# Macaron layer on 8 cores: where group 0 of the second feed-forward is split, and how the last down products and stores are cut

## The edit

- The up weights of group 0 are split inside the slots: W3's high part by ScalarE in slot 20 and its low part by VectorE in slot 21, W1's in slots 23 and 25. Before, ScalarE made both high parts after the last `y_high`, and GpSimd the low parts. W3's raw block now lies in the free half of `xn`, W1's in the other half of the key space, so both loads and those of group 1's W1 and group 0's W2 are issued under other waits.
- `AHEAD` is 6 instead of 5: one more small step of the first tile's layernorm stands ahead of the second tile's residual. The first count of idle products is 10 instead of 13.
- The last group's down products are cut in column halves: 24 products of 256 columns in four banks (`LAST`), each half with its own add and its own store.
- A tile of 128 bytes in each partition (`lead`) lies ahead of all others, so all of them lie 128 bytes further on.

```diff
+        sb("lead", [P, 32])
@@ second_feed_forward
+        LAST = [(t, slice(D // 2 * i, D // 2 * (i + 1)), (down, gate)[i][t]) for t in range(tiles) for i in range(2)]
-            for t in range(tiles):
-                sp.wait_ge(added, (NG - 1) * tiles + t + 1)
-                sp.dma_start(out[:, t, :], sh.x[:, t, :]).then_inc(stored, 16)
-            sp.wait_ge(stored, 16 * tiles)
+            for i, (t, cols, psum) in enumerate(LAST):
+                sp.wait_ge(added, (NG - 1) * tiles + i + 1)
+                sp.dma_start(out[:, t, cols], sh.x[:, t, cols]).then_inc(stored, 16)
+            sp.wait_ge(stored, 16 * len(LAST))
+            def last_downs():
+                n = NG - 1
+                s = n % 2
+                hi, lo = w_hi[n % 2][2], w_lo[n % 2][2]
+                pe.wait_ge(down_lo, n + 1)
+                pe.wait_ge(lo_done, HT * n + HT)
+                for t, half, psum in LAST:
+                    if half.start == 0:
+                        pe.wait_ge(added, tiles * n - tiles + t + 1)
+                    cols = slice(t * P, (t + 1) * P)
+                    for h in range(HT):
+                        nc.tensor.matmul(psum[:, half], hid_hi[:, s, h, cols], hi[:, h, half],
+                                         start=(h == 0), stop=False)
+                        nc.tensor.matmul(psum[:, half], hid_hi[:, s, h, cols], lo[:, h, half], start=False, stop=False)
+                        last = nc.tensor.matmul(psum[:, half], hid_lo[:, s, h, cols], hi[:, h, half],
+                                                start=False, stop=(h == HT - 1))
+                    last.then_inc(down_done, 1)
-            downs(NG - 1)
+            last_downs()
-            for t in range(tiles):
-                add(NG - 1, t)
+            for i, (t, cols, psum) in enumerate(LAST):
+                dve.wait_ge(down_done, tiles * (NG - 1) + i + 1)
+                dve.wait_ge(added, tiles * (NG - 2) + t + 1)
+                xt = sh.x[:, t, cols]
+                nc.vector.tensor_tensor(xt, xt, psum[:, cols], ALU.add).then_inc(added, 1)
@@ mixing
-    IDLE_PRODUCTS = (13, 5, 4)
+    IDLE_PRODUCTS = (10, 5, 4)
+    GROUP0_HI_AT = {END - 7: 1, END - 4: 0}
+    GROUP0_LO_AT = {END - 6: 1, END - 2: 0}
-        kh = [kh_space[:, HIST * i:HIST * (i + 1)] for i in range(2)]
-        group0 = [(sh.raw[:, 2 + m, :].rearrange("p (k c) -> p k c", c=GH), hi, lo)
-                  for m, (hi, lo) in enumerate(sh.group0_split()[:2])]
+        kh = [kh_space[:, HIST * (1 - i):HIST * (2 - i)] for i in range(2)]
+        group0_raw = (sh.raw[:, 3, :].rearrange("p (k c) -> p k c", c=GH),
+                      xn[:, 2:4, :].rearrange("p n (i c) -> p (n i) c", c=GH))
+        group0 = [(group0_raw[m], hi, lo) for m, (hi, lo) in enumerate(sh.group0_split()[:2])]
@@ mixing, sync
+            sp.wait_ge(row_done, NT - OT)
+            sp.dma_start(group0[1][0], w3g[0]).then_inc(group_loaded[1], 16)
+            sp.wait_ge(kt_done, 2 * NPAIR - 2)
+            sp.dma_start(group0[0][0], w1g[0]).then_inc(group_loaded[0], 16)
+            sp.wait_ge(group_lo, 2)
+            sp.dma_start(sh.group_raw(1)[0], w1g[1]).then_inc(next_loaded[0][1], 16)
             sp.wait_ge(kt_done, 2 * NPAIR)
-            for m, src in enumerate((w1g, w3g)):
-                sp.dma_start(group0[m][0], src[0]).then_inc(group_loaded[m], 16)
+            sp.dma_start(sh.group_raw(0)[2], w2p[0]).then_inc(next_loaded[2][0], 16)
             sp.wait_ge(state_done, U)
             for m in (1, 2):
                 sp.dma_start(sh.group_raw(1)[m], (w1g, w3g, w2p)[m][1]).then_inc(next_loaded[m][1], 16)
-            sp.wait_ge(group_lo, 2)
-            sp.dma_start(sh.group_raw(1)[0], w1g[1]).then_inc(next_loaded[0][1], 16)
-            sp.dma_start(sh.group_raw(0)[2], w2p[0]).then_inc(next_loaded[2][0], 16)
@@ mixing, gpsimd
-            for m, (raw, hi, lo) in enumerate(group0):
-                pool.wait_ge(group_hi, m + 1)
-                nc.gpsimd.tensor_tensor(lo, raw, hi, ALU.subtract).then_inc(group_lo, 1)
@@ mixing, scalar
+                if s in GROUP0_HI_AT:
+                    raw, hi, lo = group0[GROUP0_HI_AT[s]]
+                    act.wait_ge(group_loaded[GROUP0_HI_AT[s]], 16)
+                    nc.scalar.activation(hi, raw, ACT.Copy).then_inc(group_hi, 1)
...
-            for m, (raw, hi, lo) in enumerate(group0):
-                act.wait_ge(group_loaded[m], 16)
-                nc.scalar.activation(hi, raw, ACT.Copy).then_inc(group_hi, 1)
@@ mixing, vector
+                if s in GROUP0_LO_AT:
+                    raw, hi, lo = group0[GROUP0_LO_AT[s]]
+                    dve.wait_ge(group_hi, 2 - GROUP0_LO_AT[s])
+                    nc.vector.tensor_tensor(lo, raw, hi, ALU.subtract).then_inc(group_lo, 1)
...
-            AHEAD = 5
+            AHEAD = 6
```

## The computation

```python
x = x + 0.5 * ffn(layernorm(x), W1, W2, W3)
x = x + attn(layernorm(x), Wx, Ww, bw, Wk, Wv, Wr, Wout, gamma, beta)
x = x + 0.5 * ffn(layernorm(x), W1, W2, W3)

def ffn(x, W1, W2, W3):                  # D = 512, H = 2048
    hidden = silu(x @ W1.T) * (x @ W3.T)
    return fwht(hidden) @ W2.T           # Walsh-Hadamard transform along H

def attn(x, ...):                        # linear attention with a decay, 8 heads of 64
    w = sigmoid(xn @ Wx @ Ww + bw); k = xn @ Wk; v = xn @ Wv; r = sigmoid(xn @ Wr)
    # state = (1 - w_t) * state + k_t v_t ; y_t = r_t . state
    return y @ Wout
```

## Where the time went without the edit

| what | value |
|---|---|
| time, median of 3 runs | 492.36 us (491.61 to 492.61) |
| the profiled execution | 491.89 us, span of its slowest core 490.1 us |
| PE busy, share of the span | 476.5 us (97%) |
| DVE, ACT, POOL busy | 59%, 34%, 21% |
| chain that ended last | PE 93%, DVE 3%, ACT 1%, issue 1%, DMA 1% |
| last mixing slot's work on PE begins | 398.04 us |
| first product of the second feed-forward (L950) | 420.06 us |
| last down product (L970) | begins at 486.52 us, 0.39 us |
| DVE product 128x256 f32 (L1030), timeline | 0.42 us |
| ACT copy and DVE subtraction of 128x1024 f32 (L1007, L1045), timeline | 1.06 and 1.23 us |
| PE: 12 down products of 512 columns (L968 to L970), first begins to last begins | 483.80 - 481.31 = 2.49 us for 11 |
| PE: 12 up products of 256 columns (L950 to L952), first begins to next set begins | 477.07 - 475.66 = 1.41 us |

### Its profile

One profiled execution on the slowest core, in us unless ns is written; L12 is line 12 of the kernel. 1 busy time (PEld: TensorE's weight loads), 2 busy tenths in 40 slices (PEclk: granted clock), 3 DMA queues, 4 the chain that ended last, 5 costly groups with the idle time before them and its releaser, 6 DMA issues.

```text
span 490.1 us, 6480 instructions; the slowest of 8 cores (488.0 to 490.1 us)
## 1 busy us (share of the span) xinstructions
PE 476.5 (97%) x2566; PEld 399.7 (82%) x2566; DVE 291.4 (59%) x460; ACT 167.2 (34%) x255; POOL 100.7 (21%) x43
## 2 busy tenths in 40 slices
PE   5799999999999999999999999999999999999997
PEld 2368888888888888888888888988898887899996
DVE  2469898987552524352443589986585106587563
ACT  1372264435711221132213412433213222665540
POOL 0000000000730123061235332000000003475740
PEclk9799999999999999999999999999999999999999
DMA  8995016152472112020062022000000024557821
GB/s 219 326 285 168 0 36 202 45 192 66 135 190 84 37 49 86 1 83 3 1 171 88 1 86 60 1 1 1 1 0 1 1 86 122 180 162 228 200 58 43
DMA packets 27437, 45.30 MB, mean 92 GB/s; under 512 B 1552, under 2 KB 16144, under 8 KB 27152
## 3 DMA queue, kind: packets, MB, share of 16 engines
q1 hardware_dynamic: 27408, 44.90, 30.7%
HBM read 39.13 MB, written 5.77 MB: 92 GB/s over the span
## 4 chain that ended last, share of the span: by engine, by line
PE 93%; DVE 3%; ACT 1%; issue 1%; DMA 1%; SPq 0%; DVEq 0%; ACTq 0%
PE mix_pj L1233 9%; PE ffn_gate L486 6%; PE ffn_down L521 6%; PE ffn_gate L487 6%; PE ffn_down L522 6%; PE ffn_lin L487 6%; PE ffn_down L523 6%; PE ffn_gate L488 6%; PE ffn_lin L488 6%; PE ffn_lin L486 6%; PE mix_row L1233 5%; PE ffn_down L462 4%; PE mix_lv L1309 3%; PE ffn_gate L950 2%; PE ffn_lin L950 2%; PE ffn_gate L951 2%
## 5 line engine op out<-in xcount | busy, mean ns | idle before, releaser
L724 DVE TENSOR_TENSOR x<-x,ffn_down 128x512 f32<-128x512 f32 x64 | 43.4, 686 | 28.2 <-PE ffn_down L523 28.2
L705 DVE TENSOR_TENSOR ffn_hid<-ffn_silu,ffn_lin 128x512 f32<-128x512 f32 x32 | 22.0, 686 | 59.8 <-PE ffn_lin L488 53.6
L1233 PE MATMUL mix_pj<-xt,mix_w 128*128 128x256 f32 (+1 forms) x336 | 55.4, 318 | 0.0
L1233 PEld LDWEIGHTS mix_pj<-xt,mix_w 128*128 128x128 f32 x336 | 46.9, 189 | 3.9
L684 DVE TENSOR_TENSOR early<-early 128x1024 f32<-128x1024 f32 x32 | 38.7, 1219 | 0.5
L435 POOL TENSOR_TENSOR wb<-raw,wb 128x1024 fp32r<-128x1024 f32 x4 | 11.2, 2811 | 130.7 <-ACT wb L567 130.7
L587 ACT ACTIVATE ffn_silu<-ffn_gate 128x512 f32<-128x512 f32 x32 | 18.9, 591 | 54.0 <-PE ffn_gate L488 53.9
L462 PE MATMUL ffn_down<-early 128*128 128x512 f32 x32 | 19.7, 778 | 9.0 <-ACT early L628 4.6
L1226 POOL TENSOR_TENSOR wb<-raw,wb 128x1024 fp32r<-128x1024 f32 x2 | 4.8, 2398 | 102.8 <-ACT wb L1527 102.8
L486 PE MATMUL ffn_gate<-xt,wb 128*128 128x512 f32 x64 | 25.0, 391 | 0.2 <-DVE xt L196 0.2
L486 PE MATMUL ffn_gate<-xt,ffn_wb 128*128 128x512 f32 x64 | 25.0, 390 | 0.0
(11 more groups left out here) (208 smaller groups left out, 1193.0 us busy)
## 6 DMA issues: line engine op xcount, KB each, us to landing
raw<-in_w1g SPq DMA_DIRECT2D x16, 512.0 KB, 5.2
raw<-in_w3g SPq DMA_DIRECT2D x16, 512.0 KB, 6.4
raw<-w2p SPq DMA_DIRECT2D x14, 512.0 KB, 6.1
early<-in_w2t SPq DMA_DIRECT2D x4, 1024.0 KB, 9.8
w2p<-ffn_wb_f SPq DMA_DIRECT2D x8, 384.0 KB, 5.9
early<-in_wxt SPq DMA_DIRECT2D x4, 256.0 KB, 6.8
early<-in_ww SPq DMA_DIRECT2D x4, 256.0 KB, 7.3
x<-in_x SPq DMA_DIRECT2D x4, 256.0 KB, 6.8
```

The costliest lines, as they stand in the source:

```text
L705: nc.vector.tensor_tensor(hid[:, h, :], silu[:, h, :], lin[h][:, :], ALU.mult).then_inc(hid_done, 1)
L724: nc.vector.tensor_tensor(xt, xt, down[t][:, :], ALU.add).then_inc(added, 1)
L1233: last = nc.tensor.matmul(psum, lhs[a][:, kk, lcols], rhs[e][:, kk, rcols], start=(i == 0), stop=(i == len(steps) - 1))
```

## A guess before measuring

TensorE, busy for 97% of the span, was taken to bound the kernel; 492.36 - 0.43 (gap) - 0.52 (tail) = 491.4 us, 0.19% less, with a range of 490.5 to 492.3 us.

## Measured

New time over old: 0.9978, so close to no change.

The changed kernel takes 491.2 us (median of 6 runs, 490.13 to 491.31) beside 492.1 us for the kernel before (8 runs, 491.61 to 492.61); runs of both kernels in which cores had a clearly lower clock are left out of these numbers. The medians differ by 0.9 us. The measured ratio is 0.9978, with a 95% interval of 0.9968 to 0.9989: faster by 0.22%, or about 1.1 us, and the interval (0.11% to 0.32%) lies clear of no change. The profiled execution has a span of 489.5 us on its slowest core, where that of before had 490.1 us.

The account below looks back on a forecast made before the run.

Parts of the forecast that it names:

- GpSimd's subtraction held VectorE: Gap before the first up product: a tiny layernorm step takes 0.95 us instead of 0.19; removing the subtraction saves 0.43 us.
- the start of the second residual: Between output projection and first up product: residual should begin at about 412.75 instead of 413.18 us, 0.43 us less.
- The sixth small step ahead: Ahead of the second residual: fits into the wait there, costs nothing and gives next to nothing.
- The splits of the weights inside the mixing: Slots where ScalarE and VectorE idle: a 1.06 us copy and a 1.23 us subtraction fit, nothing added.
- The rival, a late load of W1: Last slots: copy and subtraction delay evacuations, TensorE waits 2.3 us, giving 493.7 us; slower by over 0.2% had chance 0.08.
- The tail: Behind the last down product: shorter add and store, less the cost of narrower products, together put at 0.52 us less.
- The last add: Tail: 0.69 us on 512 columns becomes about 0.42 us on 256, 0.27 us less.
- The last store: Tail: carries 128 KB instead of 256 KB, which took 2.1 us to land; estimated 0.35 us less.
- The halves on TensorE: Tail: 24 products of 256 columns cost 2.82 us where 12 of 512 cost 2.72, 0.1 us more.
- The 128 bytes ahead of all tiles: The lead ahead of all tiles: taken as nothing, since no row prices it.

## Afterwards

### Why the prediction was right

It named two places in which the kernel could get shorter, 0.43 us between the output projection and the second feed-forward and 0.52 us behind the first of the last products, and forecast 491.4 us. Measured were 491.2 us, with 0.52 and 0.47 us in the two places. The places and mechanisms were right. That the sum fits so closely, 0.95 us forecast and 0.99 measured, is in part luck: one place was put 0.09 us too low and the other 0.05 us too high.

**The main cause in the gap: GpSimd's subtraction held VectorE.** The gap is the stretch from the output projection's first product to the first product of the second feed-forward. Before the change GpSimd subtracted from 408.49 to 413.24 us; a VectorE step on one element per partition with two tensors read, begun at 412.30 us, took 0.95 us and ended with it, and the residual of the second tile, which stands behind it, began at 413.18 us. After the change GpSimd is idle there, the step takes 0.22 us and the residual begins at 412.66 us. With GpSimd's subtraction alone put back into the changed kernel the step took 0.85 us again and the gap grew from 12.79 to 13.39 us. With GpSimd filling an area with zeros instead the step took 0.22 us and the gap stayed 12.8 us. So it is the subtraction, and neither ScalarE's copies nor the loads nor the step order. These are VectorE's rows before the change, from the first tile's residual to the step ahead of the held one; all of them ran while GpSimd subtracted:

```profile
410.01 0.69 DVE L1663 TENSOR_TENSOR x<-x,mix_pj 128x512 f32<-128x512 f32 x1 [1.82 <-PE mix_pj L1374]
410.73 0.69 DVE L127 BATCH_NORM_STATS2 stats<-x 128x6 f32<-128x512 f32 x1
...
412.11 0.15 DVE L148 TENSOR_SCALAR small<-small 128x1 int32<-128x1 int32 x1
```

The Trainium skill, SBUF — State Buffer, section "SBUF: two separate sides", says that VectorE and GpSimd share a port pair as an exclusive lock for a whole instruction, and that a VectorE instruction with two SBUF inputs takes part in it only against GpSimd work that reads SBUF. The trace agrees: the held step read two tensors while GpSimd subtracted, the fills, which read nothing, did not hold it, and the steps with one tensor input ran through the subtraction at 0.15 us.

**Its size was put too low: 0.43 us forecast, 0.52 measured.** The term that was mis-sized is the start of the second residual, put at about 412.75 us, 0.13 us behind the end of the projection's row (412.62 us). With the subtraction gone it began at 412.66 us, 0.04 us behind that end, and 2.65 us after the first tile's residual instead of 3.18. The stretch behind it, to the second normed tile, took 4.20 us before and after, as forecast. The held step itself got shorter by 0.73 us; the 0.2 us above the gain of the gap were hidden, as the second residual then waits for the projection (with one step less ahead of it, VectorE stood idle for 0.14 us in front of it).

**The sixth small step ahead: forecast as next to nothing, and so it is.** With one step less ahead of the second residual and the 13 idle products put back the gap changed by 0.01 us.

**The splits of the weights inside the mixing: forecast as free, and so they are.** From the first mixing projection to the output projection both kernels take 105.0 us. ScalarE's copy that had waited 4.83 us for TensorE still waits 1.62 us. The rival, a late load of W1 that would cost 2.3 us, did not come: the load landed 6.2 us before its copy began.

**The tail: 0.52 us forecast, 0.47 measured, of three terms.** The main cause there is that the last add and the last store carry half as much. The last add: 0.27 us forecast and measured (0.69 to 0.42). The last store: 0.35 us forecast, 0.35 measured from the end of the last add to the end of the program (2.48 to 2.13 us). With the stores of whole tiles put back alone that stretch was 2.42 us, so 0.29 us are the store's size; the cause of the other 0.06 us is not shown. The halves on TensorE: 0.1 us more forecast, 0.15 measured (2.92 to 3.07 us up to the last add), so this cost was put too low.

The Trainium skill, DMA: Bandwidth & Descriptors, section "Anatomy of one DMA — SWDGE (gpsimd) path", gives a fixed part of about 2.0 us and one that grows with the bytes, 1 us for 436,000 bytes, for a transfer that GpSimd issues. An estimate by that page for 128 KB less is 0.30 us; the measured 0.29 us between whole and half stores agrees, though these stores are issued by SyncE. The fixed part does not fit them: by the page a half store would take 2.3 us (an estimate), and the median from issue to landing was 1.8 us.

**The 128 bytes ahead of all tiles: forecast as nothing.** Without them the gap was 12.77 to 12.80 us and the tail 5.61 to 5.66 us, as with them; an effect under 0.2 us on the loads at the start can't be excluded.

**The range.** The chance was put at 0.46 for faster by over 0.2% and 0.46 for less than that. The measured 0.22% lies on that border, and the interval, 0.11% to 0.32%, covers both sides. The medians of the times give 0.18% and the two stretches 0.99 us, 0.20%. So the result doesn't tell which of the two was right.

### What to carry to other kernels

Where TensorE is busy for 97% of the span, look for the few places in which its product waits, and read there which short row lasts longer than its twins: 0.95 us against 0.22 was the whole source of the gap's 0.52 us. Work that was moved into idle slots was free here, but its worth is what it stood in the way of, one step of VectorE and not the 4.75 us of GpSimd. At the end of a program a smaller last add and last store pay, here 0.27 and 0.35 us, but only for the last piece, and the narrower products cost TensorE 0.15 us.

### What the runs showed of the hardware

- VectorE's step that reads two tensors in SBUF waits until GpSimd's subtraction under way ends (0.85 us in the run with the subtraction put back and 0.95 us before, instead of 0.22), even for one element per partition. One-operand steps (0.15 us), the statistics (0.69 us) and the first residual, whose second input is a PSUM bank (0.69 us), were not slowed by it.
- The same wait stays in the second feed-forward, in both kernels, and TensorE is busy all the time there (30.00 of the 30 us from 420 us on). After the change, VectorE:

```profile
424.24 1.69 DVE L1053 TENSOR_TENSOR ffn_hid_lo<-ffn_hid,ffn_hid_hi 128x256 fp32r<-128x256 f32 x1 [0.48 <-ACT ffn_hid_hi L1016]
425.86 0.41 DVE L1051 TENSOR_TENSOR ffn_hid<-ffn_silu,ffn_lin 128x256 f32<-128x256 f32 x1
426.75 0.43 DVE L1053 TENSOR_TENSOR ffn_hid_lo<-ffn_hid,ffn_hid_hi 128x256 fp32r<-128x256 f32 x1 [0.48 <-ACT ffn_hid_hi L1016]
```

  The same subtraction takes 1.69 us while GpSimd subtracts (420.73 to 425.64 us) and 0.43 us after it.
- A second chip took 503.1 us for the kernel before. With the old tail, busy times and granted clock of stretches on its core 0, then on its core 6 (columns: stretch, its length, busy time and count of PE, PEld, DVE, ACT, POOL, the clock, the DMA share, GB/s):

```profile
434.00:448.00 14.00, 14.00 (x97) 13.47 (x97) 8.07 (x12) 7.34 (x12) 7.58 (x3) 0.83 0.61 175
450.00:484.00 34.00, 34.00 (x244) 32.03 (x243) 20.61 (x29) 15.96 (x27) 15.57 (x7) 1.00 0.39 112
```

```profile
441.00:450.00 9.00, 9.00 (x58) 8.47 (x57) 4.01 (x8) 3.77 (x7) 4.73 (x2) 0.81 0.48 176
450.00:484.00 34.00, 34.00 (x227) 32.05 (x226) 17.90 (x27) 15.68 (x27) 19.47 (x8) 0.88 0.38 140
```

  On the first chip the clock was 1.00 (2.4 GHz) in such stretches. Here the trace's clock records have stretches at 0.81 of it, which is neither 1.2 nor 2.4 GHz: on core 0 one from 431.3 to 446.5 us, on core 6 nine, 86 us together. Cores 0 and 1, 2 and 3, 4 and 5, and 6 and 7 have them at the same time to 0.3 us, counted from each core's start. TensorE was busy without a gap before and during the ones shown (on core 0 since 419.5 us); why they come on this chip alone stays open. There a gain of 0.5 us can't be seen in the time: the spans of its cores in this run differ by 10 us (491.0 to 500.9).
